# Two recurrent attention layers on one core: the transfers of the transposed row maxima are issued by ScalarE instead of SyncE

## The chip, the cores and the metric

One core of a Trainium2 chip runs the whole program. The metric is the time of one execution in microseconds (us), as the device measures it. Engines are called by the names of the profile: PE is TensorE (PEld its weight loads), DVE is VectorE, ACT is ScalarE, POOL is GpSimd, SP is SyncE. A name with a q behind it (SPq) is that engine's instruction queue, where DMA issues are recorded.

## The reference

The input x is 16 batches of 512 tokens by 128 features in fp32. Two layers follow each other, both in the form x + s * silu(f):

```python
xn = _layernorm(x)
s = _L0_attn_ref(xn, ...)           # 16 heads of 64, one shared key = value head, a null key, causal
g = _silu(_L0_ffn_ref(xn, ...))     # gated FFN, 128 -> 384 -> 128, int weights / 127
x = x + s * g
xn = _layernorm(x)
s = _L1_attn_ref(xn, ...)           # 16 heads of 8, own q, k, v, causal
g = _silu(_L1_ffn_ref(xn, ...))     # 64 small MLPs of width 16
x = x + s * g
```

Both attentions are softmax(q k^T * scale) v over 512 tokens with a causal mask.

## The kernel before, in words

The 16 batches are taken one after the other, and layer 1 of a batch runs beside layer 0 of the next one. Each engine has a program of its own, written out ahead; all of them walk the same list of steps, and a step's part on one engine waits by semaphore for its parts on the others. The list is written by hand: `FIRST` (layer 0 of batch 0), then `BOTH` fifteen times (layer 0 of batch i, layer 1 of batch i-1), then `LAST` (layer 1 of batch 15). So each engine is strictly in order: an instruction that waits holds up everything that stands behind it on its engine.

PSUM has 8 banks. One is kept for sums; the other seven go round in the order of the list (`Flow`). PE may write a bank for a new step only when the engine that reads the old step's result has drained it (`drained`), which is how a late ACT or DVE stops PE about seven banks later.

The steps that matter here, with the lines of the profile:

- `sm` (L883 and L896 on PE, L687 on DVE): scores with queries on the partitions, only to find the row maximum of each query. `max` (L697 to L705 on DVE) packs the maxima of a group of four heads, as a leading and a rest part, into `max_parts`.
- `mt.layer.g`: PE transposes `max_parts` (L905), ACT copies the result from PSUM to `max_t` (L454, the helper `copy`, which many steps share), and SP sends it with four DMAs of 8 rows by 128, 4 KB each, into two rows of the query operand: `q_max` in layer 0 (L376), `q1_st` in layer 1 (L379). In layer 0 ACT also takes the exponential of the null key's scores (`p_null`, L496) in the same step. For that SP waits on `drained(stp)`, the semaphore that ACT's copy raises (L372).
- `st` (L914 and L915 in layer 0, L824, L827 and L929 in layer 1 on PE): scores with keys on the partitions, from which the maximum is subtracted inside the matmul through those two rows. Its first part waits for the four DMAs (`q_rows`, `q1_rows`). ACT takes the exponential into `probs` (L505 in layer 0, L517 in layer 1) and thereby drains the bank.
- `prep0` (layer 0): ACT copies the queries to `q_max` (L454), DVE makes `q_rest` (L669), SP moves both with five DMAs (L361 to L367). `prep1` (layer 1): ACT writes `cut` for q and again for k (L484), DVE makes `q_st` and `k_st` from it (L677); the second `cut` waits for the first DVE operation.
- `ex` (L557 on ACT): four relu pieces of the FFN of layer 1, then four more. `av0` and `av1` (L960, L1057 on PE): probabilities by values; ACT copies the result out (`o`, L454).

There are 128 `mt` steps: 4 in `FIRST`, 8 in each `BOTH`, 4 in `LAST`. Those of `BOTH` stand in these places of the list (cut at "..."):

```
max.0.0 up.2 out0.7 mt.0.0 sm.0.4.0 ln.1 prep0.3 sm.0.4.1 down st.0.0.0
max.0.1 sm.0.8.0 mt.1.0 ex.4 sm.0.8.1 ex.5 mt.0.1 sm.0.8.2 sm.0.9.0 ex.6 ex.7 sm.0.9.1 sm.0.10.0 prep1.1 st.1.0.0
max.1.1 mt.0.2 st.0.6.1 st.0.7.1 st.0.6.2 st.0.7.2 ffo av1.0.0 mt.1.1 sm.1.2.0 av1.0.1 av0.3.0 sm.1.2.1 av0.3.1 st.1.1.0
max.1.2 st.1.1.2 sm.0.12.1 mt.1.2 sm.0.13.1 prep1.3 st.0.8.2 st.0.9.2 st.0.10.0 sm.0.12.2 av1.1.0 sm.1.3.0
max.1.3 st.0.11.2 st.1.2.2 mt.1.3 sm.0.15.0 ... max.0.3 av0.5.0 av1.2.1 mt.0.3 av0.5.1 st.1.3.0 den.2 st.1.3.1 st.1.3.2
```

Of the kernel before, what the change touches and what calls it, by code (L numbers as in the profile page):

```python
# [26 lines left out]
F32 = mybir.dt.float32  # L27
# [11 lines left out]
GH = H // NG  # L39
D0 = 64  # L40
# [6 lines left out]
RING = 8  # L47
# [99 lines left out]
class Flow:  # L147
# [37 lines left out]
    def bank(self, i, *name):  # L185
        return self.banks[self._plan(i, name)[0]]
# [4 lines left out]
    def drained(self, i, *name):  # L191
        return self.bank_drained[self._plan(i, name)[0]]
# [9 lines left out]
    def after(self, i, *name):  # L202

        return self._plan(i, name)[1] + 2
# [12 lines left out]
def two_layers(nc, x_d, res_d, stg_d, st2_d, wout_d, wg_d, wu_d, wd_d, out_d):  # L217
    with ExitStack() as ctx:
        def sb(name, shape, dt=F32):
            return ctx.enter_context(nc.sbuf_tensor(name, shape, dt))  # L220

        def sem(name):
            return ctx.enter_context(nc.semaphore(name))
# [26 lines left out]
        q_two, q_max = sb("q_two", [P, RING, T], F32R), sb("q_max", [P, RING, T], F32R)  # L250
        q1_st, k1_st = sb("q1_st", [P, 2, T], F32R), sb("k1_st", [P, 2, T], F32R)
# [6 lines left out]
        max_t = sb("max_t0", [2 * GH * NB, 2, P], F32R), sb("max_t1", [2 * GH * NB, 2, P], F32R)  # L258
# [25 lines left out]
        def counting(name, per, step=1, base=0):  # L284

            s = sem(name)
            counts[s.name] = per, step, base
            return s

        def count(i, s, n):  # L290

            per, step, base = counts[s.name]
            return (i * per + n + base) * step
# [15 lines left out]
        q_rows = counting("q_rows", H, 16)  # L309
        q1_rows = counting("q1_rows", NG * GH, 16)  # L310
# [9 lines left out]
        passed = sem("passed")  # L320
# [3 lines left out]
        nth, after = flow.nth, flow.after  # L324
# [4 lines left out]
        @block.sync  # L329
        def _(sp):  # L330
            sp.dma_start(res[:], res_d).then_inc(loads, 16)
            sp.dma_start(stage[:, 0:NSTG], stg_d).then_inc(loads, 16)
            sp.dma_start(stage2[:, 0:NST2], st2_d).then_inc(loads, 16)
            sp.dma_start(wout[:], wout_d.rearrange("(c p) n -> p c n", p=P)).then_inc(loads, 16)
            sp.dma_start(stage_i[:, 0:HID], wg_d).then_inc(loads, 16)
            sp.dma_start(stage_i[:, HID:2 * HID], wu_d).then_inc(loads, 16)
            sp.dma_start(stage_i[:, 2 * HID:3 * HID].rearrange("p (c n) -> p c n", c=NHID),
                         wd_d.rearrange("(c p) n -> p c n", p=P)).then_inc(loads, 16)
            xv = x_d.rearrange("b (n p) d -> b p n d", p=P)
            ov = out_d.rearrange("b (n p) d -> b p n d", p=P)  # L340
            sp.dma_start(x_t[:], xv[0]).then_inc(x_loaded, 16)
            for stp, i in flow.order:
                bank, filled, drained = flow.at(i)
                kind = stp[0]
                if kind == "xt" and stp[1] == 0:
                    sp.wait_ge(xn_made[0], count(i, xn_made[0], 1))
                    sp.sem_inc(passed, 1)
                    if i + 1 < B:
                        sp.dma_start(x_t[:], xv[i + 1]).then_inc(x_loaded, 16)
                elif kind == "lt":  # L350
                    sp.wait_ge(out_stored, count(i, out_stored, 0))
                    sp.sem_inc(passed, 1)
                    sp.dma_start(x1_t[:], xv[i]).then_inc(x_reloaded, 16)
                elif kind == "prep0":
                    p = stp[1]
                    r, made = 2 * p % RING, q_top[p % 4]
                    rest = q_rest[:, p % 2, :].bitcast(F32)
                    up, low = slice(0, D0), slice(D0, P)
                    sp.wait_ge(lead_made[0], flow.lead[stp, i])
                    sp.sem_inc(passed, 1)  # L360
                    sp.dma_start(q_two[up, r, :].bitcast(F32), q_max[up, r, :].bitcast(F32)).then_inc(made, 16)  # L361
                    sp.dma_start(q_two[low, r + 1, :].bitcast(F32), q_max[low, r, :].bitcast(F32)).then_inc(made, 16)
                    sp.wait_ge(drained(stp), after(i, stp))
                    sp.sem_inc(passed, 1)
                    sp.dma_start(q_two[low, r, :].bitcast(F32), rest[up]).then_inc(made, 16)
                    sp.dma_start(q_two[up, r + 1, :].bitcast(F32), rest[low]).then_inc(made, 16)
                    sp.dma_start(q_max[low, r + 1, :].bitcast(F32), q_max[low, r, :].bitcast(F32)).then_inc(made, 16)  # L367
                elif kind == "mt":
                    layer, g = stp[1:]
                    src = max_t[layer][:, g % 2, :].bitcast(F32)  # L370
                    sp.wait_ge(drained(stp), after(i, stp))
                    sp.sem_inc(passed, 1)  # L372
                    if layer == 0:
                        for j in range(GH):
                            r, top = (GH * g + j) % RING, (0 if j % 2 else D0)
                            sp.dma_start(q_max[top:top + 2, r, :].bitcast(F32), src[8 * j:8 * j + 8]).then_inc(q_rows, 16)  # L376
                    else:
                        for j in range(GH):
                            sp.dma_start(q1_st[32 * j + 24:32 * j + 26, g % 2, :].bitcast(F32),  # L379
                                         src[8 * j:8 * j + 8]).then_inc(q1_rows, 16)  # L380
                elif kind == "proj":
                    sp.wait_ge(out_made, count(i, out_made, 1))
                    sp.sem_inc(passed, 1)
                    sp.dma_start(ov[i], x1_t[:]).then_inc(out_stored, 16)

            sp.wait_ge(out_stored, 16 * (B + 1))
            sp.wait_ge(x_loaded, 16 * B)
# [64 lines left out]
        def _(act):  # L452
            def copy(out, in_):
                return nc.scalar.activation(out, in_, ACT.Copy)  # L454
# [4 lines left out]
            for stp, i in flow.order:  # L459
                bank, filled, drained = flow.at(i)  # L460
                kind = stp[0]
# [13 lines left out]
                elif kind == "prep1":  # L475
                    g = stp[1]
# [10 lines left out]
                elif kind == "mt":  # L487
                    layer, g = stp[1:]
                    act.wait_ge(filled(stp), nth(i, stp))
                    ps = bank(stp)  # L490
                    copy(max_t[layer][:, g % 2, :], ps[0:2 * GH * NB, 0:P]).then_inc(drained(stp), 1)
                    if layer == 0:
                        if g == 0 and i >= 1:
                            act.wait_ge(rt_made, count(i - 1, rt_made, 1))
                        act.wait_ge(p_arg_made, count(i, p_arg_made, g + 1))
                        nc.scalar.activation(p_null[:, GH * g:GH * g + GH, :], p_arg[:, GH * g:GH * g + GH, :],  # L496
                                                              ACT.Exp, scale=D0 ** -0.5).then_inc(p_null_made, 1)
# [9 lines left out]
                elif kind == "st":  # L507
                    g, u = stp[2:]
# [56 lines left out]
                elif kind == "av1" and stp[2] == 1:  # L565
                    g = stp[1]
# [609 lines left out]
```

## Time and profile before

| | |
|---|---|
| time, median of 3 runs | 2346.83 us (2346.68 to 2347.82) |
| the profiled execution's own time | 2344.65 us |
| its span | 2342.9 us |
| mean granted PE clock over the span | 0.968 of 2.4 GHz |
| busy: PE, DVE, ACT, POOL | 2149.2, 1719.6, 1237.7, 744.7 us |
| DMA queue of SP | 83824 packets, 103.58 MB, 18.1% of 16 engines |

The span is the time from the first to the last recorded instruction, 1.75 us less than the execution's own time. Busy time counts no DMA issue, semaphore or register instruction; a DMA issue has a row of its own under the queue of the engine that issues it. Idle time in square brackets behind a row is that of the engine just before it, with what ended it.

### The profile page before, as it was taken

What the parts mean: (1) busy time and instruction counts of PE and PEld (TensorE: products, weight loads), DVE (VectorE), ACT (ScalarE), POOL (GpSimd) and SP (SyncE); (2) the same over time, 40 slices, a digit from 0 to 9 for tenths busy, and PEclk for the clock granted to TensorE, in tenths of its full rate; (3) what the DMA queues carried; (4) which work ended last, traced back from release to release, by engine and by line L of the source; (5) the groups of instructions that cost most, each with busy time, mean ns of one, the idle gap of its engine ahead of it and who ended that gap; (6) DMA issues with size and microseconds to landing.
All of it is one profiled execution on the core that took longest, in us unless ns stands there. A gap on an engine that the chain in (4) does not pass through costs nothing.

```text
span 2342.9 us, 45716 instructions
## 1 busy us (share of the span) xinstructions
PE 2149.2 (92%) x15408; PEld 1421.2 (61%) x15408; DVE 1719.6 (73%) x6303; ACT 1237.7 (53%) x2561; POOL 744.7 (32%) x940
## 2 busy tenths in 40 slices
PE   3999999999999999999999999999999999999977
PEld 2575665757557575665757556565655757566543
DVE  5578685876859688685977869588685967869554
ACT  1446466464655646466464655646465564645624
POOL 1533334232332323334232332423233233332400
PEclk9999999999999999999999999999999999999977
DMA  4221220312112021120312122031121212122000
GB/s 127 58 66 31 54 47 18 78 25 60 36 40 63 18 71 36 49 48 22 74 25 60 36 50 56 14 73 34 49 48 27 69 25 70 26 55 47 14 10 6
DMA packets 84057, 106.51 MB, mean 45 GB/s; under 512 B 12144, under 2 KB 42480, under 8 KB 83568
## 3 DMA queue, kind: packets, MB, share of 16 engines
q1 hardware_dynamic: 83824, 103.58, 18.1%
q8 instruction: 124, 2.03, 0.4%
q14 instruction: 109, 0.89, 0.1%
HBM read 13.36 MB, written 4.19 MB: 7 GB/s over the span
## 4 chain that ended last, share of the span: by engine, by line
PE 61%; DVE 17%; ACT 8%; issue 7%; SPq 3%; DMA 3%; POOL 1%; DVEq 0%; POOLq 0%; ACTq 0%
PE bank L1057 7%; PE bank L960 6%; PE bank L914 6%; PE bank L883 6%; DVE bank L687 6%; PE bank L915 5%; PE bank L1007 5%; PE bank L896 3%; PE bank L818 3%; PE bank L820 3%; PE bank L819 3%; DVE rowmax L687 2%; PE bank L929 2%; ACT probs L517 2%; PE bank L849 1%
## 5 line engine op out<-in xcount | busy, mean ns | idle before, releaser
L687 DVE CUSTOM_DVE_ANT_0 bank<-bank,res 128x128 f32<-128x128 f32 (+3 forms) x2048 | 944.2, 520 | 125.4 <-PE bank L883 80.2
L422 POOL TENSOR_SCALAR_AFFINE_SELECT probs<-probs 128x256 f32<-128x256 f32 x512 | 196.1, 409 | 935.1 <-ACT probs L505 935.1
L505 ACT ACTIVATE probs<-bank 128x384 f32<-128x384 f32 (+1 forms) x768 | 363.4, 546 | 66.9 <-PE bank L915 62.3
L517 ACT ACTIVATE probs<-bank 128x384 f32<-128x384 f32 (+1 forms) x768 | 335.7, 546 | 52.0 <-PE bank L929 48.7
L914 PE MATMUL bank<-q_two,k_lead 128*128 128x256 f32 (+2 forms) x1024 | 342.5, 350 | 8.0 <-DMA q_max<-max_t 6.5
L960 PE MATMUL bank<-probs,v 128*64 128x512 f32 (+3 forms) x2048 | 318.9, 443 | 0.0
L915 PE MATMUL bank<-q_max,k_rest 128*128 128x256 f32 (+2 forms) x1024 | 314.4, 323 | 0.0
L454 ACT ACTIVATE o<-bank 128x512 f32<-128x512 f32 x192 | 114.7, 597 | 341.4 <-PE bank L960 223.3
L687 DVE DVE_READ_ACCUMULATOR2_ANT rowmax<- 128x1 f32 x2048 | 285.3, 139 | 0.3
L883 PE MATMUL bank<-k_lead,q_two 128*128 128x256 f32 (+2 forms) x1024 | 274.8, 350 | 5.0 <-DMA q_max<-q_max 2.8
L435 POOL TENSOR_TENSOR key_sum<-key_sum,probs 128x512 f32<-128x512 f32 (+1 forms) x256 | 268.2, 1048 | 20.1
L435 POOL TENSOR_TENSOR key_sum<-probs 128x768 f32<-128x768 f32 x128 | 241.3, 1885 | 14.7
L914 PEld LDWEIGHTS bank<-q_two,k_lead 128*128 128x128 f32 x1024 | 192.4, 188 | 61.7 <-issue 27.5
L960 PEld LDWEIGHTS bank<-probs,v 128*64 128x64 f32 x2048 | 126.9, 136 | 159.9 <-issue 149.1
L883 PEld LDWEIGHTS bank<-k_lead,q_two 128*128 128x128 f32 x1024 | 172.8, 190 | 66.4 <-issue 23.6
L411 POOL TENSOR_TENSOR rstd<-var_e,half_neg 128x4 f32<-128x4 f32 x32 | 32.4, 1013 | 535.0 <-DVE var_e L638 535.0
L915 PEld LDWEIGHTS bank<-q_max,k_rest 128*128 128x128 f32 x1024 | 193.3, 189 | 11.9 <-issue 3.6
L1057 PE MATMUL bank<-probs,v 128*32 128x512 f32 (+3 forms) x2048 | 166.5, 445 | 8.7 <-DVE k_st L677 6.1
L784 DVE RECIPROCAL rec<-bank 128x16 f32<-128x16 f32 x64 | 15.9, 248 | 192.6 <-PE bank L1069 192.6
L484 ACT ACTIVATE cut<-bank,res 128x512 fp32r<-128x512 f32 x128 | 99.3, 776 | 98.2 <-DVE q_st L677 63.9
L1007 PE MATMUL bank<-wout,o 128*128 128x128 f32 x1024 | 143.0, 277 | 0.0
L896 PE MATMUL bank<-k_st,q_st 32*128 32x256 f32 (+2 forms) x1024 | 127.0, 399 | 15.1 <-DVE rowmax L687 13.1
(149 smaller groups left out, 3257.9 us busy)
## 6 DMA issues: line engine op xcount, KB each, us to landing
q_two<-q_max SPq DMA_DIRECT2D x256, 128.0 KB, 2.3
q_two<-q_rest SPq DMA_DIRECT2D x256, 128.0 KB, 2.3
q_max<-q_max SPq DMA_DIRECT2D x128, 128.0 KB, 2.3
x_t<-x_dram SPq DMA_DIRECT2D x32, 256.0 KB, 3.0
q_max<-max_t SPq DMA_DIRECT2D x256, 4.0 KB
q_st<-max_t SPq DMA_DIRECT2D x256, 4.0 KB
out<-x_t SPq DMA_DIRECT2D x16, 256.0 KB, 2.3
probs<-stg_dram SPq DMA_DIRECT2D x1, 2048.0 KB, 9.7
```

The costliest lines, as they stand in the source:

```text
L422: last = nc.gpsimd.affine_select(pr[:, j], pr[:, j], [[0, 2], [1, P]], ALU.is_ge, 0.0, base=0, channel_multiplier=-1)
L435: nc.gpsimd.tensor_tensor(total[:, :, 384 - wide:384], (pr[:, :, P:T] if n == 0 else total[:, :, 384 - wide:384]), pr[:, :, at:at + wide], ...
L505: nc.scalar.activation(probs[0][:, h % GH, a:b], ps[:, 0:b - a], ACT.Exp, scale=float(D0) ** -0.5).then_inc(drained(stp), 1)
L517: nc.scalar.activation(probs[1][:, j, a:b], ps[:, 0:b - a], ACT.Exp, scale=float(D1) ** -0.5).then_inc(drained(name), 1)
L687: last = v.tensor_tensor_reduce(ps[:, at:at + w], ps[:, at:at + w], R("maskq")[:, T - w:T], 1.0, -3e38, ALU.add, ALU.max, rowmax[layer][:, ...
L883: last = mm(ps[:, at:at + w], q_two[:, h % RING, P * qb:P * qb + P], k_lead[:, 0:w], start=True, stop=True)
L896: last = mm(bank(name)[:, at:at + w], q1_st[rows, g % 2, P * qb:P * qb + P], k1_st[rows, g % 2, 0:w], start=True, stop=True)
L914: mm(ps[:, o], k_lead[:, ks], queries(q_two[:, h % RING], qs), start=True, stop=False)
L915: last = mm(ps[:, o], k_rest[:, h % 2, ks], queries(q_max[:, h % RING], qs), start=False, stop=True)
L960: last = mm(ps[D0 * c:D0 * c + D0, P * kb:T], v0[:, kb, :], pr, start=kb == 0, stop=kb == 2, skip_group_check=True)
L1007: last = mm(ps[:, c], o0[:, p, c], wout[:, p, :], start=p == 0 and n == 0, stop=False, skip_group_check=True)
L1057: last = mm(ps[32 * j:32 * j + 32, P * kb:T], v1[:, kb, at:at + 32], pr, start=kb == 0, stop=kb == 2, skip_group_check=True)
```

## The change

The four DMAs of each `mt` step leave SP's program and stand in ACT's, right behind ACT's copy to `max_t`. ACT waits there for the semaphore that its own copy raises, and then issues the four. Sources, destinations, sizes and the semaphores that PE waits for are the same.

```diff
@@ sync
-                elif kind == "mt":
-                    layer, g = stp[1:]
-                    src = max_t[layer][:, g % 2, :].bitcast(F32)
-                    sp.wait_ge(drained(stp), after(i, stp))
-                    sp.sem_inc(passed, 1)
-                    if layer == 0:
-                        for j in range(GH):
-                            r, top = (GH * g + j) % RING, (0 if j % 2 else D0)
-                            sp.dma_start(q_max[top:top + 2, r, :].bitcast(F32), src[8 * j:8 * j + 8]).then_inc(q_rows, 16)
-                    else:
-                        for j in range(GH):
-                            sp.dma_start(q1_st[32 * j + 24:32 * j + 26, g % 2, :].bitcast(F32),
-                                         src[8 * j:8 * j + 8]).then_inc(q1_rows, 16)
@@ scalar, kind == "mt"
                     copy(max_t[layer][:, g % 2, :], ps[0:2 * GH * NB, 0:P]).then_inc(drained(stp), 1)
+                    src = max_t[layer][:, g % 2, :].bitcast(F32)
+                    act.wait_ge(drained(stp), after(i, stp))
+                    act.sem_inc(passed, 1)
+                    if layer == 0:
+                        for j in range(GH):
+                            r, top = (GH * g + j) % RING, (0 if j % 2 else D0)
+                            nc.scalar.dma_start(q_max[top:top + 2, r, :].bitcast(F32), src[8 * j:8 * j + 8]).then_inc(q_rows, 16)
+                    else:
+                        for j in range(GH):
+                            nc.scalar.dma_start(q1_st[32 * j + 24:32 * j + 26, g % 2, :].bitcast(F32),
+                                         src[8 * j:8 * j + 8]).then_inc(q1_rows, 16)
```

In the kernel after, lines behind the removed block are 13 lower until the added one, and 2 lower behind it: the helper `copy` is L441, `cut` is L471, the new DMAs are L485 (layer 0) and L488 (layer 1), `p_null` is L494, the exponentials are L503 and L515, `ex` is L555.

Where the instructions go is shown at three places of a `BOTH` pass. First ACT where `mt.1.0` and `mt.0.1` stand close together, between the FFN's relu pieces and `prep1.1`. Before:

```order
L454 ACTIVATE max_t<-bank 32x128
L557 ACTIVATE o<-bank,res 128x512 x2
L454 ACTIVATE max_t<-bank 32x128
L496 ACTIVATE p_null<-p_arg 128x16
L557 ACTIVATE o<-bank,res 128x512 x2
L484 ACTIVATE cut<-bank,res 128x512 x2
L517 ACTIVATE probs<-bank 128x512 x4
```

The same place of ACT's program after:

```order
L441 ACTIVATE max_t<-bank 32x128
L488 DMA q_st<-max_t 2x4x128 x4
L555 ACTIVATE o<-bank,res 128x512 x2
L441 ACTIVATE max_t<-bank 32x128
L485 DMA q_max<-max_t 2x4x128 x4
L494 ACTIVATE p_null<-p_arg 128x16
L555 ACTIVATE o<-bank,res 128x512 x2
L471 ACTIVATE cut<-bank,res 128x512 x2
L515 ACTIVATE probs<-bank 128x512 x4
```

Eight DMA issues now stand ahead of the two `cut` operations of `prep1.1`, four of them ahead of `ex.4` and `ex.5`.

Second, ACT at `mt.0.2` and `mt.1.1`, with the exponentials of `st.0.6` and `st.0.7` between them. Before:

```order
L454 ACTIVATE max_t<-bank 32x128
L496 ACTIVATE p_null<-p_arg 128x16
L505 ACTIVATE probs<-bank 128x384 x4
L564 ACTIVATE den_s<-f 128x512
L454 ACTIVATE max_t<-bank 32x128
L454 ACTIVATE o<-bank 128x512 x2
```

After:

```order
L441 ACTIVATE max_t<-bank 32x128
L485 DMA q_max<-max_t 2x4x128 x4
L494 ACTIVATE p_null<-p_arg 128x16
L503 ACTIVATE probs<-bank 128x384 x4
L562 ACTIVATE den_s<-f 128x512
L441 ACTIVATE max_t<-bank 32x128
L488 DMA q_st<-max_t 2x4x128 x4
L441 ACTIVATE o<-bank 128x512 x2
```

Four issues stand ahead of the four exponentials, and four more ahead of the copies of `av1.0` and `av0.3` to `o`.

Third, SP at `mt.0.0`, which stands between `prep0.2` and `prep0.3`. Before:

```order
L365 DMA q_two<-q_rest 64x512
L366 DMA q_two<-q_rest 64x512
L367 DMA q_max<-q_max 64x512
L376 DMA q_max<-max_t 2x4x128 x4
L361 DMA q_two<-q_max 64x512
L362 DMA q_two<-q_max 64x512
```

After:

```order
L365 DMA q_two<-q_rest 64x512
L366 DMA q_two<-q_rest 64x512
L367 DMA q_max<-q_max 64x512
L361 DMA q_two<-q_max 64x512
L362 DMA q_two<-q_max 64x512
```

On SP the five DMAs of a `prep0` now follow directly on those of the one before.

## Rows read from the trace of the kernel before

**Rows 1.** Page, part 1: busy us, share of the span, instructions, by engine

```profile
PE 2149.2 (92%) x15408; PEld 1421.2 (61%) x15408; DVE 1719.6 (73%) x6303; ACT 1237.7 (53%) x2561; POOL 744.7 (32%) x940
```

**Rows 2.** Tile max_t and timeline of SP: issue ns min/median/max; start us, us

```profile
L376 SPq DMA_DIRECT2D q_max<-max_t x256: 597/611/787, 61.9 to 2207.7; - x128
...
1246.95 0.38 SPq L384 DMA_DIRECT2D out<-x_t  x1
```

**Rows 3.** SP's own waits over the span: us in total, times, longest

```profile
SPq L372 <- ACT max_t L454: 654.7, 98, 45.6
```

**Rows 4.** Timeline of SP at mt.1.0: start us, us, line, DMAs

```profile
1304.96 2.69 SPq L379 DMA_DIRECT2D q_st<-max_t  x4
```

**Rows 5.** Timeline of ACT at mt.1.0 and mt.0.1

```profile
1304.61 0.27 ACT L454 ACTIVATE max_t<-bank 32x128 fp32r<-32x128 f32 x1 [0.40 <-PE bank L905]
1304.84 1.45 ACT L557 ACTIVATE o<-bank,res 128x512 f32<-128x512 f32 x2
...
1307.91 0.78 ACT L484 ACTIVATE cut<-bank,res 128x512 fp32r<-128x512 f32 x1
```

**Rows 6.** Timelines of PE and of DVE in the same place

```profile
1311.02 0.60 PE L824 MATMUL bank<-ident_b,maskk_b 128*128 128x128 bf16 x4
...
1310.39 0.75 DVE L677 SCALAR_TENSOR_TENSOR k_st<-bank,res,cut 128x512 fp32r<-128x512 f32 x1 [0.91 <-ACT cut L484]
```

**Rows 7.** Timelines of ACT, PE and DVE at mt.1.2

```profile
1204.33 0.76 ACT L484 ACTIVATE cut<-bank,res 128x512 fp32r<-128x512 f32 x1
...
1207.66 0.50 PE L896 MATMUL bank<-k_st,q_st 32*128 32x512 f32 x4
...
1206.86 0.75 DVE L677 SCALAR_TENSOR_TENSOR k_st<-bank,res,cut 128x512 fp32r<-128x512 f32 x1 [0.91 <-ACT cut L484]
```

**Rows 8.** Timelines of ACT and PE at mt.0.2 and mt.1.1

```profile
1188.28 1.58 ACT L505 ACTIVATE probs<-bank 128x384 f32<-128x384 f32 x4
...
1190.58 0.27 ACT L454 ACTIVATE max_t<-bank 32x128 fp32r<-32x128 f32 x1
1192.26 0.60 ACT L454 ACTIVATE o<-bank 128x512 f32<-128x512 f32 x1 [1.41 <-PE bank L1057]
...
1190.47 0.51 PE L896 MATMUL bank<-k_st,q_st 32*128 32x512 f32 x4
...
1193.35 0.56 PE L896 MATMUL bank<-k_st,q_st 32*128 32x256 f32 x8
```

**Rows 9.** Timelines of ACT and PE behind mt.1.3 and mt.0.3

```profile
1225.07 0.60 ACT L454 ACTIVATE o<-bank 128x512 f32<-128x512 f32 x1 [3.73 <-PE bank L1057]
...
1226.50 0.60 ACT L454 ACTIVATE o<-bank 128x512 f32<-128x512 f32 x1 [0.57 <-PE bank L960]
1227.31 5.13 ACT L517 ACTIVATE probs<-bank 128x512 f32<-128x512 f32 x12 [0.21 <-PE bank L929]
...
1229.42 0.67 PE L827 MATMUL bank<-ident_b,maskk_b 128*128 128x256 bf16 x2 [0.17 <-ACT probs L517]
```

**Rows 10.** Timelines of ACT, DVE and SP behind mt.0.0

```profile
1278.09 0.60 ACT L454 ACTIVATE q_max<-bank 128x512 fp32r<-128x512 f32 x1 [0.56 <-PE bank L820]
...
1280.80 0.69 DVE L669 TENSOR_TENSOR q_rest<-bank,q_max 128x512 fp32r<-128x512 f32 x1
...
1280.34 0.54 SPq L361 DMA_DIRECT2D q_two<-q_max  x1
```

**Rows 11.** Timeline of ACT in the last pass, behind mt.1.3

```profile
2316.71 1.64 ACT L517 ACTIVATE probs<-bank 128x384 f32<-128x384 f32 x4 [0.32 <-PE bank L929]
```

**Rows 12.** Two stretches: us, busy by engine, granted PE clock, DMA share, GB/s

```profile
1247.00:1250.00 3.00, 1.25 (x18) 0.38 (x16) 1.69 (x11) 1.19 (x2) 1.47 (x2) 1.00 0.29 87
1251.00:1256.00 5.00, 3.95 (x12) 2.42 (x11) 2.46 (x10) 1.29 (x3) 0.00 (x0) 0.50 0.35 105
```

**Rows 13.** PE's waits over the span, those for these transfers

```profile
PE bank L824 <- DMA q_st<-max_t: 7.6, 16, 2.4
...
PE bank L914 <- DMA q_max<-max_t: 6.5, 16, 1.4
```

## The prediction

> **What bounds the kernel now.** The page's first part comes first: PE is busy 92% of the span, ACT 53% [rows 1]. So a delay of PE is hardly ever made up, while ACT looks free. The share does not say when ACT is free, and ACT is in order: what counts is what stands right behind each of its 128 copies to max_t and who waits for it. For that I read the timelines of ACT, PE and DVE around the eight mt steps of one pass in the middle of the run; the same list of steps runs 15 times. Then SP: it waited 654.7 us, 98 times, for the copy to max_t [rows 3], so SP mostly stands ready when a copy lands and the issues hold nobody up there.
>
> **What is removed.** 512 DMA issues leave SP. They were 0.61 us each at the median [rows 2]. Little is won. PE's matmuls waited 7.6 + 6.5 = 14.1 us in all for these transfers [rows 13], and that is mostly four issues in a row plus the landing, which stay. At mt.0.0 SP issued the next prep0 only at 1280.34, behind the four [rows 10]; the same prep0's copy on ACT will now be late instead. I count zero for the gain, 14.1 us at most.
>
> **What is added: the price of one mt on ACT.** The copy at mt.1.0 starts at 1304.61, SP's first issue at 1304.96, and its four take 2.69 us, to 1307.65 [rows 4, 5]. Before, ACT's next operation started at 1304.84, without waiting for its own copy. If ACT issues like SP, its next operation starts at about 1307.70, S = 2.9 us later. The trace holds no DMA issue by ACT. The nearest rows bound one issue between 0.38 us (the output store) and 0.79 us (the longest of these) [rows 2]. With 0.05 between issues S is 0.35 + 4 x 0.38 + 0.2 - 0.23 = 1.9 below and 3.5 above. I take 2.9, since the instruction is the very one of the 0.61 row. If every S lay on the path it would be 128 x 2.9 = 371 us. What each costs depends on what is queued behind it.
>
> **mt.1.0 and mt.0.1 (E).** No idle time of ACT lies between them and the first cut of prep1.1 at 1307.91 [rows 5]: relu pieces, copy, pieces, cut, back to back. The cut therefore comes 2 x 2.9 = 5.8 late. DVE was waiting for the cut (0.91 idle before k_st); k_st, at 1310.39, ended at 1311.14, and PE used it at 1311.02 to 1311.6 (st.1.0.1, L824, which also needs both banks of prep1.1 drained) [rows 6]. PE starts that step 5.8 late. DVE, in order, is held up as well, so its row maxima don't run ahead. E = 5.8.
>
> **mt.1.2 (B).** The cut at 1204.33 follows the copy at once. k_st, from 1206.86 to 1207.61, is what PE's sm.1.3.0 at 1207.66 needs [rows 7]. The slack is 0.05: B = 2.8.
>
> **mt.0.2 and mt.1.1 (A).** The four exponentials at 1188.28 move to 1191.2 and end at 1192.8 instead of 1189.9. They drain the four banks that sm.1.2.0 writes at 1190.47; PE gets through that at 1192.9, 2.4 late [rows 8]. The copy of mt.1.1 goes from 1190.58 to 1193.5, and its four issues end at 1196.5. Behind them stands the copy of av1.0 to o (0.60 us), which drains the first bank of sm.1.2.1. It ends at 1197.1, but PE, 2.4 late, wants the bank at 1193.35 + 2.4 = 1195.8. PE loses another 1.4. A = 3.8. The 1.41 us for which ACT waited before that copy is the slack that is used up here.
>
> **mt.1.3 and mt.0.3 (C).** Behind mt.1.3 ACT was idle 3.73 us, more than S: nothing. Behind mt.0.3 it was idle 0.57 and 0.21 us, and then twelve exponentials follow back to back, for the fifth of which PE waited (L827 at 1229.42) [rows 9]. C = 2.9 - 0.8 = 2.1; I take 2.0.
>
> **mt.0.0 (D).** Behind it the copy to q_max moves from 1278.09 to 1280.3, ending at 1280.9. DVE had other work until 1280.80, when it made q_rest [rows 10], so it starts 0.1 late. The five DMAs of prep0.3 start some 0.6 late, and their user comes a whole group later. D = 0.1.
>
> One pass: 5.8 + 2.8 + 3.8 + 2.0 + 0.1 = 14.5; fifteen passes: 218 us. In the first batch only layer 0's mt steps stand, with as much idle time behind them as at D: 0. In the last pass the exponentials behind mt.1.3 had 0.32 us of slack [rows 11], and those behind mt.1.1 lie alike: 2 x 2.3 = 4.6, say 5 us.
>
> **The clock.** In the stretch 1247 to 1250 PE was busy 1.25 of 3 us, at the full clock; from 1251 to 1256 the granted clock was 0.50, that is 1.2 GHz, with 3.95 us of PE work in it, which at 2.4 GHz would be about 2 [rows 12]. A hole in PE's work is followed by one fall there. At E the change makes holes that add up to 5.8 us: PE waits before ex.7 (its bank is drained by the first relu piece, which is one S late), before st.1.0.0 (a bank drained by ex.6, two S late) and before st.1.0.1, with little work between. I count one fall per pass, at the price of that row with its edges, 2.5 us: 15 x 2.5 = 37 us. Lower bound none, upper two falls.
>
> **Sum.** 2344.65 us, the profiled execution's own time (its span of 2342.9 and 1.75 around it), + 218 + 5 + 37 = 2605. The median of the runs is 2.2 us above that execution: 2607 us.
>
> The Trainium skill has a rule for just this move ("DMA: Bandwidth & Descriptors", section "Issuing engines are not separate DMA queues"): transfers issued by ACT, SP or POOL end on the same 16 DMA engines, so spreading them saves only the issuing sequencer's time, which is usually small beside the DMA. In this trace four issues take 2.69 us [rows 4]; the rule's first half speaks against any gain, its second half would make the loss small, and is the second rival below.
>
> **The rivals.**
>
> 1. *The stalls fall into ACT's idle time.* For it: ACT idles 47%, and at D and behind mt.1.3 it does hide the stall [rows 9, 10]. Against: E and B have no idle time behind them. If DVE's and PE's buffers swallowed them too, only the clock's and A's rests would remain; with half of the sum hidden 2347 + 130 = 2477, with everything hidden 2347. Chance 7%, most of it above 2400.
>
> 2. *An issue costs ACT next to nothing* (it hands over and goes on). Then S is the wait for its own copy alone: 0.35 + 0.05 - 0.23 = 0.17, E 0.34, B 0.17, A 0.2: 0.7 a pass, 10 us in all, 2357 us. For it: no row shows ACT issuing. Against: SP's 512 rows never go under 0.597 us. By the page named above that is the small issue time of its rule. Chance 4%.
>
> 3. *Faster.* The transfers leave without the hop from ACT to SP, and ACT's issuing is free. The place is PE's wait for q_max and q_st: all 14.1 us [rows 13] would go, 2333 us. With E, A and B costing 4 S a pass, or 60 S in all, it decides only if S is under 14.1 / 60 = 0.24 us, against 2.9 from the rows. Chance 2%.
>
> 4. *Worse than forecast:* ACT issues at 0.79 us, S = 3.5. Then E is 7.0, B 3.5, A 4.9, C 2.7, D 0.7, 18.8 a pass; with two falls of the clock 23.8, times 15 = 357, + 6: 2347 + 363 = 2710 us. Chance 7%.
>
> **How the numbers follow.** The forecast (stalls of 1.9 to 3.5 us, mostly handed on to PE) has 80%. Its low end: at S = 1.9, E 3.8, B 1.9, A 1.8, C 1.1, 8.6 a pass, 129 + 2, no clock term: 2478. The range is 2480 to 2690 us; outside are rivals 2 and 3, the lower part of rival 1 and most of rival 4. Within 0.2% of before (4.7 us, about what a measurement of this kernel can tell from no change): 3%, the part of rivals 1 and 2 in which nearly all is hidden. Faster by more: 2%. Slower by more: 95%.
>
> **What the changed profile would show.** DMA issues under ACT's queue, 512 of them, about 0.61 us each (right) or far less (rival 2). ACT's next operation about 3.1 us after the start of each copy to max_t. At E the cut of prep1.1 about 9 us after the start of mt.1.0's copy, instead of 3.3. PE waiting for ACT and DVE at L824, L896 and L827, some 14 us a pass more. The clock at 0.50 once more per pass, behind mt.0.1. The distance from one pass to the next 17 us longer. Busy times of PE (but for the clock), DVE and ACT unchanged. Wrong would make it: an issue of another length on ACT; transfers that land later from ACT's queue; a stretch behind a stall in which PE waits for DVE anyway and catches up.

## The result, and the profile after

The changed kernel takes 2637.47 us (median of 4 runs, 2626.14 to 2637.65) against 2346.88: ratio 1.1234, 95% interval 1.1207 to 1.1261. That is 291 us slower, where 260 were forecast (2607 us, range 2480 to 2690). Of all executions named in this document one, 3906.95 us among the four of x2, was in a slow state of the device, and no comparison uses it. The profiled execution has a span of 2635.6 us and a mean granted clock of 0.920, against 2342.9 us and 0.968.

The page after: busy time by engine from part 1, and the chain that ended last from part 4.

```profile
PE 2293.5 (87%) x15408; PEld 1490.3 (57%) x15408; DVE 1730.3 (66%) x6303; ACT 1243.7 (47%) x2561; POOL 740.9 (28%) x940
...
PE 50%; DVE 16%; ACT 14%; ACTq 9%; issue 7%; POOL 1%; DMA 1%; SPq 1%; DVEq 0%; POOLq 0%
```

ACT and DVE did the same work in the same time as before [rows 1]; ACT even looks emptier, 47% instead of 53%, because its DMA issues are not counted as busy. They stand in the chain instead: ACTq, 9%. PE has the same 15408 instructions, and yet its busy time is 144 us longer. Most of that is the clock: a mean of 0.920 instead of 0.968 over these spans means about 420 us at 0.50 instead of 150, and the work done in the 270 us more takes twice its time, which adds at most 135 us (an estimate). The rest are matmuls that come one at a time where they ran side by side, as behind mt.0.2 below. PE's idle time, the span less its busy time, grew by 148 us.

The issues themselves, by tile max_t in the trace after (duration in ns, min/median/max):

```profile
L485 ACTq DMA_DIRECT2D q_max<-max_t x256: 620/621/1237, 63.7 to 2495.5; - x128
L488 ACTq DMA_DIRECT2D q_st<-max_t x256: 620/621/647, 187.4 to 2608.7; - x128
```

An issue costs ACT 0.62 us, as it cost SP 0.61 [rows 2]. The term on which all else rests was right. (Only the very first of the 512 took 1.24 us.) ACT around mt.1.0 and mt.0.1, from its timeline after (start, duration):

```profile
1462.58 0.27 ACT L441 ACTIVATE max_t<-bank 32x128 fp32r<-32x128 f32 x1 [0.38 <-PE bank L903]
1462.95 2.59 ACTq L488 DMA_DIRECT2D q_st<-max_t  x4
1465.65 1.45 ACT L555 ACTIVATE o<-bank,res 128x512 f32<-128x512 f32 x2 [2.80 <-issue]
1466.99 0.25 ACT L441 ACTIVATE max_t<-bank 32x128 fp32r<-32x128 f32 x1
1467.35 2.57 ACTq L485 DMA_DIRECT2D q_max<-max_t  x4
...
1471.41 0.78 ACT L471 ACTIVATE cut<-bank,res 128x512 fp32r<-128x512 f32 x1
```

The next operation starts 3.07 us after the copy, where it was 0.23 [rows 5]: S = 2.84. The first cut comes 8.83 us after mt.1.0's copy instead of 3.30, 5.5 later. PE, in the same place, and behind mt.1.2:

```profile
1474.68 0.42 PE L822 MATMUL bank<-ident_b,maskk_b 128*128 128x128 bf16 x3 [0.80 <-DVE k_st L675]
...
1358.94 0.80 PE L894 MATMUL bank<-k_st,q_st 32*128 32x512 f32 x4 [2.91 <-DVE k_st L675]
1359.67 2.36 PE L1055 MATMUL bank<-probs,v 128*32 128x384 f32 x16
```

The hole behind mt.1.2 is 2.91 us long, where there was none [rows 7]. The next row is the surprise: 16 matmuls of av1.1.1 take 2.36 us. The same form takes 1.28 us where the clock is full (L1055 at 1377.78 in the same trace). The windows show the granted clock in the holes' wake (the columns are those of [rows 12]):

```profile
1355.00:1358.00 3.00, 1.03 (x16) 0.26 (x8) 0.75 (x1) 1.46 (x2) 0.00 (x0) 1.00 0.01 3
1359.00:1364.00 5.00, 5.00 (x29) 2.05 (x30) 2.99 (x10) 1.30 (x3) 4.51 (x5) 0.50 0.00 0
1386.00:1389.00 3.00, 3.00 (x15) 2.38 (x15) 0.00 (x0) 2.94 (x9) 0.00 (x0) 0.50 0.00 0
1468.00:1472.00 4.00, 3.08 (x14) 1.78 (x12) 0.99 (x6) 2.04 (x4) 0.00 (x0) 0.62 0.01 4
```

PE had been busy 1.03 of 3 us at the full clock, and then did 5 us of work, without a gap, at 0.50, which is 1.2 GHz. The third row is the same behind mt.0.3. The fourth is the fall at E. There the slow matmuls fill time in which PE would have waited for ACT: behind them it still waits 0.53 and 0.39 us for the relu pieces to drain their banks.

Behind mt.0.2 PE waits for the exponentials (first row; 1.2 us in 14 of the 15 passes, 1.52 in this one). Then its four matmuls come one at a time, as ACT drains their banks, 1.54 us where they took 0.51 [rows 8], and those behind them run slowly (second row). Behind mt.0.0 DVE starts q_rest 3.81 us after mt.0.0's copy at 1434.71, where it was 3.65 (before: copy 1277.15, q_rest 1280.80 [rows 10]):

```profile
1336.15 1.54 PE L894 MATMUL bank<-k_st,q_st 32*128 32x512 f32 x4 [1.52 <-ACT probs L503]
1337.62 2.13 PE L1055 MATMUL bank<-probs,v 128*32 128x384 f32 x16
...
1438.52 0.69 DVE L667 TENSOR_TENSOR q_rest<-bank,q_max 128x512 fp32r<-128x512 f32 x1
```

PE's waits for these transfers went from 7.6 + 6.5 us [rows 13] to 3.6 + 5.9. Its waits for the last DMA of a `prep0` went up, from 2.8 us (the last row, from the trace before) to 7.7:

```profile
PE bank L912 <- DMA q_max<-max_t: 5.9, 16, 1.8
...
PE bank L822 <- DMA q_st<-max_t: 3.6, 2, 2.5
...
PE bank L881 <- DMA q_max<-q_max: 7.7, 7, 3.2
...
PE bank L883 <- DMA q_max<-q_max: 2.8, 2, 2.1
```

To see which place costs what, I took the start times of the 120 copies to max_t in the 15 passes of both traces and averaged the distance from each to the next (us; the last one over 14 passes):

| from, to | before | after | more | forecast |
|---|---|---|---|---|
| mt.0.0, mt.1.0 (D) | 27.32 | 27.94 | 0.62 | 0.1 |
| mt.1.0, mt.0.1, mt.0.2 (E) | 23.57 | 29.48 | 5.91 | 5.8 |
| mt.0.2, mt.1.1, mt.1.2 (A) | 16.16 | 19.99 | 3.83 | 3.8 |
| mt.1.2, mt.1.3 (B) | 16.92 | 22.10 | 5.18 | 2.8 |
| mt.1.3, mt.0.3 | 4.49 | 4.49 | 0.00 | 0 |
| mt.0.3, next mt.0.0 (C) | 51.52 | 55.25 | 3.73 | 2.0 |
| clock (in the rows above as measured) | | | | 2.5 (expected at E) |
| a pass | 139.98 | 159.25 | 19.27 | 17.0 |

Fifteen passes make 289 us of the 293 by which the span grew.

### The profile page after: what moved, and what is told of

It reads as the page before. It is cut to its first block, busy times and chain, and to the rows that moved or that the text cites. A ratio compares the mean times of both kernels' runs of the same rounds, so it can differ in the third digit from the quotient of the medians.

```text
span 2635.6 us, 45716 instructions
## 1 busy us (share of the span) xinstructions
PE 2293.5 (87%) x15408; PEld 1490.3 (57%) x15408; DVE 1730.3 (66%) x6303; ACT 1243.7 (47%) x2561; POOL 740.9 (28%) x940
## 4 chain that ended last, share of the span: by engine, by line
PE 50%; DVE 16%; ACT 14%; ACTq 9%; issue 7%; POOL 1%; DMA 1%; SPq 1%; DVEq 0%; POOLq 0%
ACTq L485 6%; PE bank L1055 5%; DVE bank L685 5%; PE bank L958 5%; PE bank L912 5%; PE bank L881 4%; PE bank L1005 4%; ACT probs L515 4%; PE bank L913 4%; ACTq L488 3%; PE bank L894 3%; PE bank L816 2%; PE bank L818 2%; PE bank L817 2%; DVE rowmax L685 2%
## 5 line engine op out<-in xcount | busy, mean ns | idle before, releaser
L503 ACT ACTIVATE probs<-bank 128x384 f32<-128x384 f32 (+1 forms) x768 | 366.0, 533 | 91.3 <-PE bank L913 84.7
L515 ACT ACTIVATE probs<-bank 128x384 f32<-128x384 f32 (+1 forms) x768 | 337.1, 540 | 65.0 <-PE bank L927 52.1
L912 PE MATMUL bank<-q_two,k_lead 128*128 128x256 f32 (+2 forms) x1024 | 356.6, 364 | 7.4 <-DMA q_max<-max_t 5.9
L958 PE MATMUL bank<-probs,v 128*64 128x512 f32 (+3 forms) x2048 | 328.6, 453 | 0.0
L913 PE MATMUL bank<-q_max,k_rest 128*128 128x256 f32 (+2 forms) x1024 | 327.2, 336 | 0.0
L881 PE MATMUL bank<-k_lead,q_two 128*128 128x256 f32 (+2 forms) x1024 | 284.6, 359 | 8.9 <-DMA q_max<-q_max 7.7
L441 ACT ACTIVATE o<-bank 128x512 f32<-128x512 f32 x192 | 114.4, 596 | 362.0 <-PE bank L958 208.8
L912 PEld LDWEIGHTS bank<-q_two,k_lead 128*128 128x128 f32 x1024 | 202.2, 197 | 62.0 <-issue 29.3
L881 PEld LDWEIGHTS bank<-k_lead,q_two 128*128 128x128 f32 x1024 | 180.2, 196 | 72.8 <-issue 26.9
L894 PE MATMUL bank<-k_st,q_st 32*128 32x256 f32 (+2 forms) x1024 | 144.1, 411 | 83.2 <-DVE k_st L675 45.6
L913 PEld LDWEIGHTS bank<-q_max,k_rest 128*128 128x128 f32 x1024 | 202.8, 198 | 13.5 <-issue 3.6
L1055 PE MATMUL bank<-probs,v 128*32 128x512 f32 (+3 forms) x2048 | 190.8, 498 | 10.4 <-ACT probs L515 6.6
L894 PEld LDWEIGHTS bank<-k_st,q_st 32*128 32x128 f32 x1024 | 73.2, 188 | 166.3 <-issue 60.0
L471 ACT ACTIVATE cut<-bank,res 128x512 fp32r<-128x512 f32 x128 | 99.5, 777 | 137.6 <-DVE q_st L675 61.8
```

The costliest lines, as they stand in the source:

```text
L503: nc.scalar.activation(probs[0][:, h % GH, a:b], ps[:, 0:b - a], ACT.Exp, scale=float(D0) ** -0.5).then_inc(drained(stp), 1)
L515: nc.scalar.activation(probs[1][:, j, a:b], ps[:, 0:b - a], ACT.Exp, scale=float(D1) ** -0.5).then_inc(drained(name), 1)
L881: last = mm(ps[:, at:at + w], q_two[:, h % RING, P * qb:P * qb + P], k_lead[:, 0:w], start=True, stop=True)
L894: last = mm(bank(name)[:, at:at + w], q1_st[rows, g % 2, P * qb:P * qb + P], k1_st[rows, g % 2, 0:w], start=True, stop=True)
L912: mm(ps[:, o], k_lead[:, ks], queries(q_two[:, h % RING], qs), start=True, stop=False)
L913: last = mm(ps[:, o], k_rest[:, h % 2, ks], queries(q_max[:, h % RING], qs), start=False, stop=True)
```

## The experiments

All start from the kernel before. A helper `issue(engine, ...)` holds the wait for the copy's semaphore and the four DMAs as they were, and a function `share(stp)` says which engine issues which of the four heads' transfers in a step (SP, ACT; `None` means that ACT does not even wait). Only `share` changes, and in two kernels a loop of PE. (`share` returns a third entry, which is `none` and unused in all of them.) Ratios are to the kernel before on the same chip. The times are medians; a difference in us is the ratio less 1, times the median of before. "Distances" are those of the table, and the time at the half clock is read between the same two copies.

**x1: ACT waits for its own copy, but issues nothing.**

```diff
+            return every, none, none
```

> All 512 transfers are issued by SyncE as before; ScalarE only waits, behind each copy to max_t, for the semaphore of its own copy. Theory A (the issuing itself is the price): S is about 0.2 us per mt step, four of the eight steps of a pass hand it on to TensorE, 0.7 us a pass, 10 us in all: about 2357 us, with no further fall of the clock. Theory B (the price is mostly ScalarE standing still for its own copy and starting again, not the four issues): most of the 290 us comes back, 2500 us or more.

2344.42 us against 2344.75, ratio 0.9997 (0.9988 to 1.0006): nothing. ACT's next operation after mt.1.0's copy at 1301.67 shows the wait:

```profile
1302.11 1.45 ACT L563 ACTIVATE o<-bank,res 128x512 f32<-128x512 f32 x2 [0.17 <-ACT max_t L458]
```

It starts 0.44 us after the copy instead of 0.23, so the S of 0.2 is there. In the table's distances E's first part grew by 0.21 us and B by 0.29, and the pass as a whole did not (139.99 us): about as much came back behind mt.0.3, where the half clock lasted 3.7 us a pass instead of 5.9. That was so in more than one execution: the mean granted clock was 0.968 to 0.977 (median 0.974) in the eleven of x1, and 0.958 to 0.969 (median 0.966) in the fifteen of before beside them. So the price is the issuing. The second rival's stalls, 0.7 us a pass, are nearly there (0.5), but its 10 us are not, since the clock gave them back. Why the clock fell less there is not shown.

**x2: two of the four transfers from each queue.**

```diff
+            return range(2, GH), range(2), none
```

> Of the four transfers of each mt step ScalarE issues two and SyncE the other two at the same time. Theory A (each issue costs ScalarE 0.64 us): S is 0.2 + 2 x 0.65 = 1.5 us instead of 2.8; E costs 3.0, B 1.5, A about 1, C 0.7, D 0: 6.2 us a pass plus a last pass of 1.5, some 95 us: 2440 us if TensorE's clock does not fall further. Theory C (the clock is paid above a certain size of hole): the falls behind mt.0.2, mt.1.2 and mt.0.3 are gone, since their holes are halved, so the time is less than half of the way to 2637, that is under 2492 us. If the price were proportional to the number of issues: 2492 us. A gain of 1.3 us at each st.0.0.0 and st.1.0.0, where the four issues in a row were waited for, goes off that.

2453.5 us, ratio 1.0456 (1.0440 to 1.0472), 107 us slower: half of the issues, 37% of the loss. The distance of the passes grew by 7.3 us, of which B has 2.0, E 2.95, A 1.15, C 1.0 and D 0.2, with little more time at the half clock than before (7.3 us a pass instead of 5.9). The hole behind mt.1.2 is 1.74 us long now, and the clock fell behind it in only two of 15 passes; there the way to mt.1.3 took 20.2 us, in the others 18.7 or little more. While both queues issue, an issue takes 0.61 to 0.67 us (medians).

**x3: only where ACT stood idle behind the copy.**

```diff
+            return (none, every, none) if stp[1:] in ((0, 0), (1, 3)) else (every, None, none)
```

> ScalarE issues the transfers only in the mt.0.0 and mt.1.3 steps (32 of 128), where it stood idle behind the copy to max_t; SyncE issues the rest. Theory A (a stall costs what of it is not covered by ScalarE's own idle time): 0 for mt.1.3, 0.1 to 0.4 us for mt.0.0 and one 2.3 us at the last pass's mt.1.3: 2350 to 2355 us, and no further fall of the clock. Theory D (every stall of ScalarE reaches TensorE, idle time or not): 32 of 128 steps, a quarter of 290 us: about 2419 us.

2355.89 us against 2344.75, ratio 1.0040 (1.0027 to 1.0053), 9 us for a quarter of the steps. mt.1.3 costs nothing in any of the 15 passes (4.49 us to the next copy, as before). In the last pass it does cost: ACT's next exponential starts 3.01 us after the copy at 2323.99, where it was 0.58 (copy at 2316.13, [rows 11]): 2.4 us more, and 2.3 were forecast.

```profile
2327.00 1.64 ACT L523 ACTIVATE probs<-bank 128x384 f32<-128x384 f32 x4 [2.75 <-issue]
```

mt.0.0 costs 0.73 us a pass, more than the forecast 0.1 and more than expected here: some 0.3 us in 13 passes, and 3.3 and 3.5 us in two, in which PE waited 1.5 and 1.7 us for the late `prep0`'s last DMA (L889) and the clock fell as well. The one of the first batch costs 1.9 us (16.2 us to the next copy instead of 14.3), which the prediction had at zero. Theory A holds, with D somewhat larger.

**x4, x9, x10, x11, x6: one place at a time.**

```diff
+            return (none, every, none) if stp[1:] == (1, 2) else (every, None, none)
+            return (none, every, none) if stp[1:] in ((1, 0), (0, 1)) else (every, None, none)
```

The first line is that of x4; x9 has (0, 2) in it, x10 (1, 1) and x11 (0, 3). The second is that of x6.

> ScalarE issues the transfers only in the mt.1.2 steps (16 of 128); SyncE issues the rest. By the prediction's term B alone, 2.8 us a pass, 15 x 2.8 = 42 us, and nothing in the last pass: 2389 us. By the trace of the changed kernel, in which this place costs 5.7 us a pass (2.9 us of hole and then matmuls at the half clock): 15 x 5.7 = 85 us, about 2432 us, with one more fall of the clock per pass, behind mt.1.2. If the extra 2.8 us there came from another stall before it (a knock-on of mt.0.2 and mt.1.1) it is gone here and the time is 2389.

x4: 2416.18 us, ratio 1.0303 (1.0289 to 1.0317), 71 us. By the distances mt.1.2 costs 4.76 us a pass by itself (5.18 in the full change). PE behind the hole, and the clock there:

```profile
1244.02 0.80 PE L902 MATMUL bank<-k_st,q_st 32*128 32x512 f32 x4 [2.92 <-DVE k_st L683]
1244.75 2.36 PE L1063 MATMUL bank<-probs,v 128*32 128x384 f32 x16
```

```profile
1242.00:1244.00 2.00, 0.00 (x0) 0.00 (x0) 1.09 (x3) 1.60 (x4) 0.00 (x0) 0.80 0.00 0
1244.00:1248.00 4.00, 3.98 (x22) 1.72 (x23) 3.07 (x10) 1.03 (x2) 3.77 (x4) 0.50 0.00 0
```

The same hole of 2.9 us and the same slow matmuls as in the full change, so it is no knock-on of mt.0.2 and mt.1.1. It is less than the 85 us expected, since that was read from one pass, and the fall differs from pass to pass (4.3 us at the half clock on average). The passes themselves part the hole from the clock. In two of the 15 the clock did not fall, and the way from mt.1.2 to mt.1.3 took 19.85 us, 2.9 more than before; in the other 13 it took 21.3 to 22.5. One of the two, with the same hole and full speed behind it (the last row is of the windows):

```profile
1101.09 0.51 PE L902 MATMUL bank<-k_st,q_st 32*128 32x512 f32 x4 [2.91 <-DVE k_st L683]
1101.53 1.28 PE L1063 MATMUL bank<-probs,v 128*32 128x384 f32 x16
...
1101.00:1105.00 4.00, 3.91 (x35) 1.85 (x37) 3.66 (x12) 2.23 (x6) 3.69 (x4) 1.00 0.02 4
```

> ScalarE issues the transfers only in the mt.1.0 and mt.0.1 steps; SyncE issues the rest. Both stalls lie one behind the other ahead of the first cut of prep1.1. Theory A (E = 5.5 to 5.8 us a pass, both stalls in full, with the fall of the clock lying inside the second hole and so free): 15 x 5.5 = 83 us and up to 2 us for the last pass, in which mt.1.0 has 5.3 us of idle time behind it: about 2428 us. Theory B (the second stall is swallowed by the first, since TensorE is late already): 15 x 2.9 = 43 us, 2388 us. Theory C (the fall costs here as much as behind mt.1.2): 15 x 8 = 120 us, 2465 us.

x6: 2434.1 us, ratio 1.0373 (1.0359 to 1.0387), 88 us: 2.85 us a pass behind mt.1.0 and 2.87 behind mt.0.1. The stalls arrive nearly in full, 2.85 and some 2.5 us. The half clock, 4.8 us a pass, costs nothing in 12 passes and about 1.6 us in the three in which it lasted longest, 0.3 a pass.

> ScalarE issues the transfers only in the mt.0.2 steps (16 of 128). Theory A (stall plus fall of the clock, as read in the changed kernel's trace at this place: 2.6 us of hole, then 1.7 us by matmuls at the half clock): 4.3 us x 15 = 65 us, about 2411 us. By the prediction's term, 2.4 us and no fall: 36 us, 2382 us.

x9: 2399.42 us, ratio 1.0242 (1.0227 to 1.0257), 57 us: between the two, 2.58 us up to the copy of mt.1.1 and 1.45 behind it, with 3.6 us at the half clock. Of the 2.58 PE's trace shows only 1.21 as idle; the rest is the four matmuls that come one at a time. In two passes the clock did not fall, and there nothing was lost behind the copy of mt.1.1 (13.5 us instead of 13.59). So the 1.45 is all the clock's.

> ScalarE issues the transfers only in the mt.1.1 steps (16 of 128). ScalarE had 1.41 us of idle time before the copy of av1.0 that stands behind them. Theory A (the stall of 2.9 us less that slack, the hole too small for the clock to fall): 1.4 us x 15 = 21 us, and 2 us in the last pass, 2369 us. If this hole makes the clock fall too: 3 us a pass, 2390 us. In the changed kernel this stall seemed to cost nothing, since TensorE was late already.

x10: 2357.85 us, ratio 1.0064 (1.0047 to 1.0081), 15 us: 0.93 us a pass and no time at the half clock. In the full change the places mt.0.2 and mt.1.1 together cost 3.83, less than 2.58 + 1.45 + 0.93 = 4.96: there the slow matmuls lie ahead of the wait for the copy of av1.0 and fill part of it.

> ScalarE issues the transfers only in the mt.0.3 steps (16 of 128). By the prediction's term C, the stall of 2.9 us less 0.8 us of slack: 2.0 us x 15 = 30 us, 2376 us. Theory A (with a fall of the clock behind the hole as in the changed kernel, 1.2 us more, and 0.4 us given back at the start of the next pass): 2.9 us x 15 = 43 us, 2389 us. If the parts add up, x3, x4, x6, x9, x10 and this one together come to the 290 us of the whole change.

x11: 2392.11 us, ratio 1.0207 (1.0192 to 1.0222), 49 us: 3.4 us a pass instead of 2.0, with 10.0 us at the half clock in the stretch up to the next mt.0.0 instead of 5.9. In the one pass in which that did not grow the stretch took 53.7 us, 2.1 more than before, the forecast stall; in the others it took about 55.1.

The parts add up: 0.0040 + 0.0303 + 0.0373 + 0.0242 + 0.0064 + 0.0207 = 0.1229, against 0.1234 for the whole. In part they do so by offset: mt.0.2 and mt.1.1 cost 1.1 us a pass less together than apart, while B, C and E cost 0.2 to 0.4 us more each in the whole change.

**x5: x4 with the hole filled by useless work.** This is the test of the clock, since it adds work and should gain time.

```diff
                     ps = bank("av1", g)
-                    for kb in ((0, 3), (1, 2))[part]:
+                    for kb in ((0, 0, 0, 0, 3) if g == 1 else (0, 3), (1, 2))[part]:
```

> As the kernel in which only the mt.1.2 transfers are issued by ScalarE (2416 us), but TensorE does useless work in the hole that this makes: in av1.1.0 the first key block's matmuls are done four times instead of once (each starts its sums anew, so the result is the same), about 0.98 us for each of the three repetitions, 2.9 us, as long as the hole. Theory A (a hole of 2.9 us costs 2.9 us, and the other 1.9 us of the 4.8 us per pass are matmuls at the half clock behind it): with the hole filled the clock does not fall behind mt.1.2, and the kernel is faster in spite of the added work: 2.9 us x 15 = 44 us over before, about 2389 us. Theory B (the other 1.9 us are a real wait, for ScalarE, VectorE or a bank): nothing is won, the added work may spill over the hole, 2416 to 2425 us.

2392.44 us, ratio 1.0200 (1.0187 to 1.0214): 24 us less than x4, by 0.0103 of the ratio, with 384 matmuls more. PE in the same place, and the clock:

```profile
1228.63 3.86 PE L1063 MATMUL bank<-probs,v 128*32 128x512 f32 x40
1232.83 0.51 PE L902 MATMUL bank<-k_st,q_st 32*128 32x512 f32 x4 [0.34 <-DVE k_st L683]
1233.27 1.28 PE L1063 MATMUL bank<-probs,v 128*32 128x384 f32 x16
```

```profile
1231.00:1233.00 2.00, 1.66 (x24) 0.57 (x16) 1.09 (x3) 1.79 (x4) 0.18 (x1) 1.00 0.00 0
1233.00:1235.00 2.00, 2.00 (x22) 0.91 (x23) 1.66 (x7) 0.62 (x2) 1.85 (x3) 1.00 0.00 0
```

PE still waits for the same k_st, but the wait seen is 0.34 instead of 2.92 us; the matmuls behind it take 1.28 instead of 2.36 us. The place costs 2.99 us a pass instead of 4.76, and the half clock is gone from it in all 15 passes. 13 of them take 19.85 us from mt.1.2 to mt.1.3, the time of x4's two passes without a fall. So the hole costs its length, and the falls another 1.8 us a pass. Theory A holds. The passes won 27 us; the last one, where the added work has no hole to fill, gave 3 back.

**x7: the whole change, with two holes filled.**

```diff
-                    for kb in ((0, 3), (1, 2))[part]:
+                    for kb in (((0, 0, 3), (0, 0, 0, 0, 3), (0, 3), (0, 3))[g], (1, 2))[part]:
```

> The whole change, with useless work of TensorE in two of its holes: av1.0.0 does the matmuls of its first key block twice (about 1 us in the hole behind mt.0.2), av1.1.0 four times (about 2.9 us in the hole behind mt.1.2). The result is the same. Theory A (the holes are followed by matmuls at the half clock that cost about 1.7 us behind mt.0.2 and 2.8 us behind mt.1.2): both falls are gone, 4.5 us x 15 = 67 us faster than the change alone, 2570 us. If only the second fall goes, 2595 us. Theory B (those microseconds are waits): 2637 us or more.

2601.61 us, ratio 1.1102 (1.1085 to 1.1119), 31 us less than the change alone by the ratios: half of what was expected. At mt.1.2 the distance fell from 22.10 to 19.86 us, as it should. At mt.0.2 and mt.1.1 it fell by only 0.36. I had counted the whole 1.7 us there as the clock's, but with the clock up the wait behind mt.1.1 shows itself (0.93 us, as x10 has it), so the fall was mostly hidden by that. And the last pass, where the added work finds no such holes, is 7 us longer.

**x8 and x12: only mt.0.0, two transfers from each queue.** The one place where PE waited for the transfer, and ACT had room for a short stall.

```diff
+            return (range(2, GH), range(2), none) if stp[1:] == (0, 0) else (every, None, none)
```

> An attempt at a version faster than both: only in the mt.0.0 steps ScalarE issues two of the four transfers while SyncE issues the other two; all other steps as before. Theory A (TensorE's wait for these transfers, 6.5 us of matmul waits in 16 passes, is the row of four issues, of which two now go beside each other, and ScalarE's stall of 1.5 us lies in front of a copy that VectorE takes up only 2 us later): 5 to 6 us faster, about 2339 us, ratio 0.9977. Theory B (the stall of ScalarE outweighs it): 0 to 6 us slower.

> The kernel of x8 once more, unchanged: two of the four transfers of mt.0.0 issued by ScalarE beside SyncE's two. Its first measurement gave 0.9982 of before, but in its trace the mean distance from one pass to the next was that of before (139.98 against 139.95 us), and what it had less stood in the first and the last pass, where other kernels with small changes had it less too (ratios 0.9997 and 1.0064). Theory A (the gain is real, wherever it comes from): again 0.998, below 0.9995. Theory B (it was the spread of the first and last pass from run to run): within 0.1% of before.

x8 gave 2340.24 us, ratio 0.9982 (0.9973 to 0.9991). x12, the same kernel, gave 2343.78 against 2344.35, ratio 0.9998 (0.9989 to 1.0007). It is no faster kernel. Two places of PE's timeline in x8 tell why (the first st.0.0.0, then the transposes of xt.1):

```profile
1278.90 0.48 PE L920 MATMUL bank<-q_two,k_lead 128*128 128x512 f32 x1
...
1282.03 0.66 PE L848 MATMUL bank<-res,xn 128*128 128x128 f32 x4 [0.36 <-DVE xn L651]
```

The wait of 0.3 us for q_max is gone, and 3 us later PE waits 0.36 us for DVE's xn, in all 15 passes, for which it had waited in none before. The first wait had only hidden the second. The pass kept its 139.98 us. What x8 had less stood in the first and last pass, which differ by some 3 us from one execution to another.

## Why the prediction was right, and where it was not

**The price of one mt on ACT.** Forecast S = 2.9 from SP's rows; measured 2.84 (0.62 us an issue). Right, and x1 shows that it is the issuing, not the wait.

**Who is behind ACT.** Following the queue behind each copy was the right reading. With the clock's part taken out, by the passes without a fall or with a short one and by x5 and x7, the stalls are 5.4 us a pass at E (forecast 5.8), 3.4 at A (3.8), 3.0 at B (2.8), 2.0 at C (2.0), 0.6 at D (0.1) and nothing behind mt.1.3: 14.4, where 14.5 were forecast. That E and A came out at 5.91 and 3.83 as a whole is in part luck: the second piece of A is 0.9 us by itself (x10) and not 1.4, and slow matmuls made up for what both lacked. The wait of PE that the prediction looked for is not all idle time in the trace: idle time grew by 148 us, 10 us a pass and not 14, as matmuls that come one at a time, or slowly, count as busy.

**D and the first batch** were too low: 0.6 instead of 0.1 a pass, and 1.9 us at the first batch's mt.0.0 instead of 0. The prediction put the user of the late `prep0` a whole group later. In a few passes PE did wait for it (7.7 us in all instead of 2.8). This is 9 us of the whole. **The last pass**: of the two stalls of 2.3 us, the one behind mt.1.3 came. The other can't be seen: from the last mt.0.3 on the change adds 4.9 us, of which C should have 3.7, and this stretch differs by some 3 us between executions anyway.

**The clock** is the mis-sized term. It was "one fall per pass at E, 2.5 us": 37 us. The trace shows up to four more falls per pass: at E and at B in every pass, at C in 13 of 14 and at A in 11 of 15. What they cost, by place, is 5.18 - 2.99 = 2.2 us at B, 3.73 - 2.0 = 1.7 at C, 0.4 at A (x7) and 0.5 at E, where five passes with a long fall took 1.6 us more than the ten others. For C no run filled the hole; the 2.0 taken off is the forecast stall, which the one pass of x11 with no more half clock than before bears out (2.1). That is 4.8 us a pass, 72 us instead of 37: 35 us of a miss of 31. What E and A cost less than forecast and D and B more cancels nearly. The prediction named one place, that of the largest holes, and there the fall was nearly free. What counts is the work that PE has right behind the hole.

**The rivals.** ACT's idle time hid the whole stall only at mt.1.3, where it stands directly behind the copy (x3); an issue is not cheap on ACT (0.62 us); the gain of 14.1 us on PE's waits was not to be had, since where the wait vanished another took its place (x8). The Trainium skill ("DMA: Bandwidth & Descriptors", section "Issuing engines are not separate DMA queues") says that spreading transfers over the issuing engines saves only the issuing sequencer's time. x8 agrees: two issues from each queue took away PE's wait for q_max, and x12 was no faster. It also calls that time usually small beside the DMA. Here it is not: at mt.0.0 of every pass before, PE starts st.0.0.0 1.75 us after the fourth issue began. That is the most that this transfer can have taken with its issue, 0.61 us is the issue, and the four issues together take 2.6 us.

## What to carry to other kernels

A DMA issue is an instruction of the engine that issues it, 0.6 us long in these runs, and in no row of busy time; give it to an engine whose queue has nothing urgent behind it, and read that from the timeline at the place itself, not from the busy share. Where TensorE is the bound, as here, a hole costs its length and, if the clock falls and work follows at once, more: the hole of 2.9 us cost another 1.8 to 2.2 us at 1.2 GHz. When the hole can't be avoided, work without use in it can pay. A short wait of the bounding engine is no gain in hand until it is known what would end next.

## What the runs showed of the hardware

- ACT issues a DMA of this kind in 0.62 us (median of 512), SP in 0.61. The first of the whole program took 1.24 us on ACT.
- The length of PE's idle time alone did not tell whether the clock would fall. At mt.1.2 it fell behind 1.74 us of it in 2 of 15 passes (x2) and behind 2.92 us in 13 (x4); at mt.0.2 it fell in 13 of 15 behind only 1.21 us, with four matmuls one at a time after it (x9). The lower level was 0.50 each time.
- Filling a hole of 2.9 us with repeated matmuls gained 24 us (x5); filling that one and the one at mt.0.2 gained 31 us (x7), over the same kernels without.
- The kernel before differs by up to 7 us between executions (2341.4 to 2348.1 over all chips used), and the interval of one comparison excluded 1 for a kernel that was no faster (x8, x12).
